# Own item orders for the two ends of two transformer stacks, and rounding steps of a quantised FFN moved from VectorE to ScalarE

## The diff under test

It gives `pre`, `first`, `last` and `post` their own orders, their own `FILL` and their own choice of queue for the stacking DMAs; `middle` keeps its own. In `first`, the values of sequence 0 are the first item and `center` of sequence 1 the second; in `pre`, the context's values stand directly behind the two first projections. A `pv` item now also waits for the values. In stage 5, the first rounding step of the sigmoid and of `up` goes from DVE's `tensor_scalar` to ScalarE's `Identity` with a bias, the order of DVE's steps follows, and six instead of three matmuls on constants stand between the weights' transposes and the projections. The long tables are cut; the items of `last` are reordered throughout.

```diff
+PRE_PLACES = {
+    'load': {('n0',): 0},
+    'proj': {(0, 0): 1, (0, 1): 2},
+    'vals': {(2,): 3},
+    'hi': {(0, 0): 4, (0, 1): 9},
+    'st': {(0, 0, 0): 5, (0, 0, 1): 12, (0, 0, 2): 16, (0, 0, 3): 6, (0, 0, 4): 8, (0, 0, 5): 7, (0, 1, 0): 14,
+        (0, 1, 1): 13, (0, 1, 2): 10, (0, 1, 3): 11, (0, 1, 4): 17, (0, 1, 5): 15},
+}
...
+FIRST_PLACES = {
+    'vals': {(0,): 0, (1,): 114, (2,): 379},
+    'center': {(0, 0): 328, (0, 1): 172, (0, 2): 305, (1, 0): 1, (1, 1): 281},
+    'score': {(0, 0, 0, 0): 2, (0, 0, 0, 1): 3, (0, 0, 0, 2): 4, (0, 0, 0, 3): 5, (0, 0, 0, 4): 6, (0, 0, 0, 5):
+        7, (0, 0, 0, 6): 8, (0, 0, 0, 7): 9, (0, 0, 1, 0): 10, (0, 0, 1, 1): 11, (0, 0, 1, 2): 14, (0, 0, 1, 3):
+        15, (0, 0, 1, 4): 16, (0, 0, 1, 5): 19, (0, 0, 1, 6): 21, (0, 0, 1, 7): 23, (0, 0, 2, 0): 26, (0, 0, 2,
...
+    'proj': {(0, 0): 344, (0, 1): 349, (0, 2): 185, (0, 3): 80, (1, 0): 46, (1, 1): 61, (1, 2): 293},
...
+LAST_PLACES = {
+    'score': {(0, 0, 0, 0): 0, (0, 0, 0, 1): 1, (0, 0, 0, 2): 2, (0, 0, 0, 3): 3, (0, 0, 0, 4): 4, (0, 0, 0, 5):
+        5, (0, 0, 0, 6): 7, (0, 0, 0, 7): 9, (0, 0, 1, 0): 11, (0, 0, 1, 1): 12, (0, 0, 1, 2): 14, (0, 0, 1, 3):
...
+POST_PLACES = {
+    'center': {(1, 2): 0},
+    'var': {(1, 2): 1},
+    'load': {('cout',): 5, ('ffn',): 8, ('n2',): 2},
+    'apply': {(1, 2): 3},
+    'f1': {(1, 0): 4, (1, 1): 6},
+    'f2': {(1,): 7},
+}
...
     first_norm = [(("center", b, 3), 1) for b in range(B)] + [(("gain", 0), 1)] + [(("var", b, 3), 1) for b in range(B)] \
         + [(("apply", 0, 0), 1)] + [(("apply", b, 3), 1) for b in range(B)]
-    return {"pre": first_norm + walk([rest]), "first": walk([own, pre]), "middle": walk([post, own, pre]),
-            "last": walk([post, own]), "post": walk([post])}
+    orders = {"pre": first_norm + walk([rest]), "first": walk([own, pre]), "middle": walk([post, own, pre]),
+              "last": walk([post, own]), "post": walk([post])}
+    for name, skipped, places in (("pre", len(first_norm), PRE_PLACES), ("first", 0, FIRST_PLACES), ("last", 0, LAST_PLACES),
+                                  ("post", 0, POST_PLACES)):
+        at = {(kind, *which): n for kind, all_of in places.items() for which, n in all_of.items()}
+        own = orders[name][skipped:]
+        assert {item for item, _ in own} == set(at) and sorted(at.values()) == list(range(len(own)))
+        orders[name][skipped:] = sorted(own, key=lambda x: at[x[0]])
+    return orders
 
 
 RING = {"s": 3, "e": 2}
...
-        ACT_STACKS = (("st", 0, 0, 0), ("st", 0, 1, 4), ("st", 1, 0, 0), ("st", 1, 0, 1), ("st", 1, 0, 4),
-                      ("st", 1, 1, 5), ("st", 1, 2, 0), ("st", 1, 2, 1))
-
-
-
-        FILL = {('center', 0, 2): 1, ('out', 0, 1): 1, ('out', 1, 1): 3, ('score', 0, 0, 0, 1): 1, ('score',
-                0, 0, 0, 2): 1, ('score', 0, 0, 0, 3): 1, ('score', 0, 0, 0, 4): 1, ('score', 0, 0, 0, 7): 1,
-                ('score', 0, 0, 1, 0): 1, ('score', 0, 0, 1, 4): 1, ('score', 1, 0, 0, 0): 1, ('score', 1, 0,
-                2, 1): 1, ('score', 1, 1, 0, 0): 2, ('var', 0, 2): 1}
+        ACT_STACKS = {"pre": (("st", 0, 0, 0), ("st", 0, 0, 1), ("st", 0, 0, 3), ("st", 0, 1, 0), ("st", 0, 1,
+                      1), ("st", 0, 1, 5)), "first": (("st", 0, 0, 0), ("st", 0, 1, 4), ("st", 0, 2, 0), ("st",
+                      1, 0, 3), ("st", 1, 0, 4), ("st", 1, 1, 0), ("st", 1, 1, 4), ("st", 1, 2, 1), ("st", 1, 2,
+                      3)), "middle": (("st", 0, 0, 0), ("st", 0, 1, 4), ("st", 1, 0, 0), ("st", 1, 0, 1), ("st",
+                      1, 0, 4), ("st", 1, 1, 5), ("st", 1, 2, 0), ("st", 1, 2, 1)), "last": (("st", 0, 2, 3),
+                      ("st", 1, 0, 2), ("st", 1, 0, 4), ("st", 1, 0, 5), ("st", 1, 1, 0), ("st", 1, 1, 5),
+                      ("st", 1, 2, 0), ("st", 1, 2, 1)), "post": ()}
+
+
+
+        FILL = {"pre": {}, "first": {("center", 1, 0): 3, ("score", 0, 0, 0, 0): 3, ("exp", 0, 0, 1, 0, 0): 1,
+                ("proj", 1, 2): 1, ("out", 0, 1): 1, ("var", 0, 2): 1, ("score", 1, 1, 0, 0): 2, ("proj", 0, 0):
+                1, ("out", 1, 1): 3}, "middle": {("center", 0, 2): 1, ("out", 0, 1): 1, ("out", 1, 1): 3,
+                ("score", 0, 0, 0, 1): 1, ("score", 0, 0, 0, 2): 1, ("score", 0, 0, 0, 3): 1, ("score", 0, 0, 0,
+                4): 1, ("score", 0, 0, 0, 7): 1, ("score", 0, 0, 1, 0): 1, ("score", 0, 0, 1, 4): 1, ("score",
+                1, 0, 0, 0): 1, ("score", 1, 0, 2, 1): 1, ("score", 1, 1, 0, 0): 2, ("var", 0, 2): 1}, "last":
+                {("score", 0, 0, 0, 1): 1, ("score", 0, 0, 0, 2): 1, ("score", 0, 0, 0, 3): 1, ("score", 0, 0,
+                0, 4): 1, ("score", 0, 0, 1, 0): 1, ("score", 0, 0, 1, 1): 1, ("score", 0, 0, 1, 4): 1,
+                ("score", 0, 0, 1, 6): 1, ("out", 0, 1): 2, ("var", 0, 2): 1, ("score", 1, 1, 0, 0): 2,
+                ("score", 1, 1, 2, 2): 1, ("exp", 1, 1, 1, 1, 0): 1, ("out", 1, 1): 3}, "post": {("center", 1,
+                2): 1, ("var", 1, 2): 1, ("f1", 1, 0): 2}}
 
         def stack_pe_items(pe, z, c):
             def fill(it, dst):
-                hold(pe, dst, FILL.get(it, 0))
...
 
             def pv(it):
                 _, b, a, g, kt = it
-                pe.wait_ge(e_free, z.after("e", ("exp", b, a, g, 1, kt), it))
+                ready = z.after("e", ("exp", b, a, g, 1, kt), it)
+                if g == 0 and kt == 0:
+                    ready = max(ready, z.after("e", ("vals", 2 if a else b), it))
+                pe.wait_ge(e_free, ready)
                 if g % 2 == 0 and kt == 0:
                     pe.wait_ge(v_free, z.ahead("evac", it))
                 slot = chunk_no(b, a, g, kt) % NPROB
...
+        PRODS5 = staggered("sig2", "prod", "max_prod")
         STEPS5 = [("max_x", 0), ("max_x", 1)] + scales("x") + [("x1", 0), ("x1", 1), ("x2", 0), ("x2", 1)] \
             + [("max_gate", i) for i in range(TILES5)] + scales("gate")[:1] + [("max_up", 0), ("max_up", 1)] \
             + scales("gate")[1:] + staggered("gate1", "gate2") + [("max_up", i) for i in range(2, TILES5)] \
-            + scales("up")[:1] + staggered("sig1", "sig2", "prod", "max_prod") + scales("prod")[:1] + scales("up")[1:] \
-            + [("up1", i) for i in range(TILES5)] + scales("prod")[1:] + [("whole", "prod")] \
+            + scales("up")[:1] + PRODS5[:6] + scales("up")[1:] + PRODS5[6:] + scales("prod") + [("whole", "prod")] \
             + staggered("prod1", "out", "max_out") + scales("out") + [("inv2", "out")] + staggered("out1", "out2")
...
-            hold(pe, bank(7), 3)
+            hold(pe, bank(7), 6)
...
             for i in range(TILES5):
-                act.wait_ge(s5["dve"], at5["dve"] + STEP5["up1", i])
+                act.wait_ge(s5["sigmoid"], at5["sigmoid"] + i + 1)
+                act.activation(tile5(sig5, i), tile5(sig5, i), ACT.Identity, bias=magic_on, scale=65536.0)\
+                   .then_inc(s5["sigmoid"], 1)
+            act.wait_ge(s5["dve"], at5["dve"] + STEP5["inv", "up"])
+            for i in range(TILES5):
+                act.activation(tile5(up5, i), tile5(up5, i), ACT.Identity, bias=magic_on, scale=inv5["up"])\
+                   .then_inc(s5["up_whole"], 1)
+            for i in range(TILES5):
+                act.wait_ge(s5["up_whole"], at5["up_whole"] + i + 1)
                 act.activation(tile5(up5, i), tile5(up5, i), ACT.Identity, bias=magic_off).then_inc(s5["up_whole"], 1)
...
-                elif kind == "sig1":
-                    ve.wait_ge(s5["sigmoid"], at5["sigmoid"] + i + 1)
-                    ve.tensor_scalar(sig, sig, 65536.0, MAGIC, ALU.mult, ALU.add).then_inc(s5["dve"], 1)
                 elif kind == "sig2":
-                    after(("sig1", i))
+                    ve.wait_ge(s5["sigmoid"], at5["sigmoid"] + TILES5 + i + 1)
                     ve.tensor_scalar(sig, sig, MAGIC, 65535.0, ALU.subtract, ALU.min).then_inc(s5["dve"], 1)
...
-                elif kind == "up1":
-                    after(("inv", "up"))
-                    ve.tensor_scalar(up, up, inv5["up"], MAGIC, ALU.mult, ALU.add).then_inc(s5["dve"], 1)
                 elif kind == "prod1":
                     after(("inv", "prod"))
                     ve.tensor_scalar(prod, prod, inv5["prod"], MAGIC, ALU.mult, ALU.add).then_inc(s5["dve"], 1)
                 elif kind == "out":
 
                     after(("prod1", i))
-                    ve.wait_ge(s5["up_whole"], at5["up_whole"] + i + 1)
+                    ve.wait_ge(s5["up_whole"], at5["up_whole"] + TILES5 + i + 1)
                     ve.scalar_tensor_tensor(prod, prod, MAGIC, up, ALU.subtract, ALU.mult).then_inc(s5["dve"], 1)
```

More of the change, by code:

```diff
@@ L140 @@
 }
+PRE_PLACES = {
[10 more added lines that the diff above has]
+    'score': {(0, 0, 0, 0): 2, (0, 0, 0, 1): 3, (0, 0, 0, 2): 4, (0, 0, 0, 3): 5, (0, 0, 0, 4): 6, (0, 0, 0, 5):
[15 rows of a table added]
+    'msplit': {(0, 0, 0): 12, (0, 0, 1): 25, (0, 0, 2): 44, (0, 0, 3): 85, (0, 1, 0): 230, (0, 1, 1): 240, (0,
```

(99 more changed lines are left out.)

## The computation

```python
# stages 4 and 6: B, L, D = 2, 512, 128; 16 heads of 8; context of 154 tokens; DFF = 512
for i in range(6):
    xn = _adaln(x, noise_emb, n1_w[i], n1_b[i])
    q, k, v = split(xn @ qkv_w[i].T)          # q and k get rotary positions
    x = x + _attn(q, k, v, src_mask).reshape(B, L, D) @ so_w[i].T
    xn = _adaln(x, noise_emb, n2_w[i], n2_b[i])
    q = _rope(xn @ cq_w[i].T); k = _rope(context @ ck_w[i].T); v = context @ cv_w[i].T
    x = x + _attn(q, k, v, ctx_mask).reshape(B, L, D) @ co_w[i].T
    xn = _adaln(x, noise_emb, n3_w[i], n3_b[i])
    h = gelu(xn @ f1_w[i].T + f1_b[i])
    x = x + (h @ f2_w[i].T + f2_b[i])

# stage 5: act_qdq rounds to 16 bits with one scale for the whole tensor (its largest magnitude)
x = act_qdq(x)
up = act_qdq(x @ lpbq_dequant(w_up).T)        # 1024 x 384
gate = act_qdq(x @ lpbq_dequant(w_gate).T)
sig = fixed_qdq_u16(jax.nn.sigmoid(gate))     # round(sig * 65536), clipped
gate = act_qdq(gate * sig)
o = act_qdq(gate * up)
return o @ lpbq_dequant(w_down).T
```

## The kernel as it stood

| | |
|---|---|
| median of 3 runs | 3218.59 us |
| the profiled execution, and its span | 3212.27 us, 3210.2 us |
| PE, DVE, ACT, POOL busy | 91%, 67%, 59%, 26% of the span |
| chain that ended last, by engine | PE 65%, DVE 14%, ACT 7%, SP's DMA queue 7%, issue 4% |
| stack in stage 4: first score matmuls, end | about 690 us, 1853 us |
| stage 5 | 1854 us to 1916 us |
| stack in stage 6: first score matmuls | 1940 us |
| matmuls of line 360 on the chain, 1943 to 1962 us | 7 pieces, 9.28 us |
| mean granted clock, 1940 to 1990 us, by 10 us | 0.63, 1.00, 0.66, 0.74, 0.92 |
| PE busy, 1940 to 1990 us, by 10 us | 7.20, 8.34, 9.57, 8.72, 9.77 us |
| DVE busy, 1940 to 1990 us, by 10 us | 4.36, 9.50, 6.73, 8.20, 9.03 us |

### Its profile

The page is one execution under the profiler, slowest core; times in us unless marked ns, Lnnn a source line. Parts: engine busy times, 40 slices in busy tenths (PEclk is TensorE's granted clock), DMA queues, the critical chain, the costliest instruction groups (busy, mean ns, idle before and its releaser), DMA issues.

```text
span 3210.2 us, 44948 instructions
## 1 busy us (share of the span) xinstructions
PE 2926.8 (91%) x15719; PEld 1035.3 (32%) x15719; DVE 2160.2 (67%) x3813; ACT 1889.8 (59%) x2677; POOL 823.8 (26%) x1327
## 2 busy tenths in 40 slices
PE   7898999979999999999999867999999999999988
PEld 3474444322322323222232222232322323232236
DVE  4316887649586785967668377768586776858634
ACT  5533444437667584775858533857667584766742
POOL 0003555532322222222213102223222222232211
PEclk9999999989999999999999978999999999999999
DMA  1101000001111111111101001011111111111130
GB/s 47 60 1 27 1 1 1 12 22 43 36 34 32 34 46 39 39 34 44 36 30 51 26 9 40 24 39 50 40 32 35 43 33 39 47 35 38 33 132 7
DMA packets 125506, 110.10 MB, mean 34 GB/s; under 512 B 49978, under 2 KB 116068, under 8 KB 125284
## 3 DMA queue, kind: packets, MB, share of 16 engines
q1 hardware_dynamic: 111460, 94.65, 9.8%
q10 hardware_dynamic: 13824, 12.59, 1.3%
HBM read 41.96 MB, written 0.52 MB: 13 GB/s over the span
## 4 chain that ended last, share of the span: by engine, by line
PE 65%; DVE 14%; ACT 7%; SPq 7%; issue 4%; DMA 2%; POOL 1%; ACTq 0%; DVEq 0%; POOLq 0%
PE ps L533 9%; SPq L437 6%; PE ps L471 6%; PE ps L360 5%; PE ps L504 4%; DVE arena L816 4%; PE ps L602 4%; PE ps L645 3%; ACT arena L686 3%; PE ps L661 3%; PE ps L1531 3%; PE ps L1519 3%; PE ps L479 2%; DMA arena<-arena 2%; PE ps L554 2%
## 5 line engine op out<-in xcount | busy, mean ns | idle before, releaser
L816 DVE TENSOR_REDUCE arena<-ps 128x1 f32<-128x512 f32 x1536 | 961.8, 683 | 100.2 <-PE ps L471 87.6
L686 ACT ACTIVATE arena<-ps 128x1024 f32<-128x1024 f32 x960 | 931.7, 1022 | 133.2 <-PE ps L504 127.4
L533 PE MATMUL ps<-arena 128*32 128x512 f32 x3840 | 507.4, 610 | 0.0
L471 PE MATMUL ps<-arena 49*128 49x512 bf16 x1536 | 373.0, 389 | 82.9 <-issue 36.6
L504 PE MATMUL ps<-arena 52*128 52x512 bf16 x1920 | 352.6, 387 | 27.6 <-ACT arena L686 21.0
L818 DVE TENSOR_REDUCE arena<-ps 128x3 f32<-128x462 f32 (+1 forms) x576 | 305.9, 580 | 88.5 <-PE ps L479 80.4
L913 POOL TENSOR_TENSOR arena<-arena,zeros 128x16 bf16<-128x16 f32 x192 | 42.6, 222 | 1184.3 <-DVE arena L816 792.1
L360 PE MATMUL ps<-consts 128*128 128x512 f32 x536 | 281.0, 630 | 24.3 <-DVE arena L2123 23.7
L471 PEld LDWEIGHTS ps<-arena 49*128 49x128 bf16 x1536 | 101.2, 93 | 483.5 <-DVE arena L816 366.7
L504 PEld LDWEIGHTS ps<-arena 52*128 52x128 bf16 x1920 | 90.9, 94 | 315.9 <-ACT arena L686 180.7
L1596 ACT ACTIVATE arena<-ps 128x1024 f32<-128x1024 f32 x96 | 98.1, 1022 | 156.3 <-DVE ps L1681 153.0
(11 more groups left out here) (385 smaller groups left out, 4265.3 us busy)
## 6 DMA issues: line engine op xcount, KB each, us to landing
arena<-arena SPq DMA_DIRECT2D x672, 64.0 KB
arena<-we_dram SPq DMA_DIRECT2D x24, 578.5 KB, 8.1
arena<-arena ACTq DMA_DIRECT2D x192, 64.0 KB
w<-weights_dram SPq DMA_DIRECT2D x26, 320.0 KB, 3.1
w<-weights_dram SPq DMA_DIRECT2D x13, 512.0 KB, 4.2
arena<-arena SPq DMA_DIRECT2D x384, 6.0 KB
arena<-arena SPq DMA_DIRECT2D x288, 19.2 KB
w<-weights_dram SPq DMA_DIRECT2D x39, 128.0 KB, 2.2
```

What stands on the lines that cost most here:

```text
L471: pe.matmul(s_bank(slot + r), qst[b][rows, idx, P * qt:P * (qt + 1)], kst[b][rows, idx, :], start=True, stop=True).then_inc(s_full, 1)
L533: mm = pe.matmul(bank(7)[32 * j:32 * j + 32, :], v, prob[:, slot, j, :], start=(g % 2 == 0 and kt == 0), stop=(a == 0 and g % 2 == 1 and k ...
L686: act.activation(prob[:, chunk_no(b, a, g, kt) % NPROB, 2 * p:2 * p + 2, :], e_bank(slot).rearrange("p (j n) -> p j n", j=2), ACT.Exp, sca ...
L816: op = ve.tensor_reduce(nmax[:, g % 2, r, n:n + 1], s_bank(slot + r), AX.X, ALU.max, negate=True)
```

## Measured

The changed kernel took 3201.09 us (median of 16 runs, 3189.19 to 3218.54), the kernel before 3218.27 us in its 16 runs (3206.91 to 3225.53): 17.2 us less by the medians. The profiled execution of the changed kernel lies near the upper end of these, at 3214.13 us. So the two traces are compared stage by stage, and not by their spans.

A forecast was written before the change was run, and what follows sets the result against it. Stacking DMAs, mostly SyncE's issues, were taken to bound the stacks' starts, and VectorE stage 5. The sum 3218.6 - 24 (both stacks) - 3 (stage 5) = 3192, adjusted for gains given back, gave 3196 us, range 3178 to 3212.

The forecast's parts named there:

- 12 us for each stack: Stack start, first layer and stack end together: 12 us less per stack, 24 for both.
- 4 us taken off: Gains given back at the next layer's start: the summed 3192 us becomes a forecast of 3196 us.
- First layers: Behind each stack's first scores: 5 of 9 us of matmuls on constants back, 2 more from sequence 1's earlier norm and projections.
- the larger term: First layers: line 360's matmuls on constants, 9.28 us on the chain, mostly moved ahead of scores; 5 us expected back.
- The strongest counter-case: First layer's start: TensorE stays at half clock, up to 25 us more per stack, about 3240 us; chance of slower 0.05.
- Stacking issues: Each stack's start: six of twelve stacking items on ScalarE's queue, not two; some five issues leave the chain, about 3 us.
- Last layers: Each stack's end: sequence 1's attention thins out, its chain to FFN is serial; a new order saves about 2 us.
- Stage 5: VectorE's chain: twelve roundings, 4.4 us, go to ScalarE; GpSimd's largest-product reduction shows, about 1 us; net 3 us less.

The follow-up runs named there:

- the orders alone: The changed kernel with the stage 5 part taken out, so stage 5 as before: 3210.81 us (11 runs), ratio 0.9953 (0.9930 to 0.9976) to the kernel before.

## Looking back

### Why the prediction was right, and where its terms were off

The prediction was 3196 us, 22 us less; 3201 us was measured, 17 us less and inside its range. Its sum was 12 us for each stack and 3 us for stage 5, less 4 us taken off. By the traces a stack gave about 5 us and stage 5 7.2 us, of which 5.5 by the change. So the time came out in the range partly by luck: the stacks were counted too high, and stage 5, counted too low, and the 4 us taken off made up for part of it.

The main cause of the measured outcome is shown in two places. The first layer of each stack fell from 190 to 185 us in the main because seven matmuls on constants, whose results nothing uses, left the front of its scores: with the old ones put back in the new order the first layers took 195.2 and 191.4 us and the whole kernel 0.9986 of the kernel before, and most of that time was lost ahead of sequence 1's norm, where the seven stand. Over all profiles the first layers took 189.4 to 191.8 us with the old orders and 183.5 to 188.8 with the new ones and the new matmuls on constants. And stage 5 fell from 62.1 to 54.9 us by two steps: rounding steps went from VectorE to ScalarE (3.8 us), and three more matmuls on constants ran ahead of its projections (1.4 us: without them these took 8.55 us, with them 7.12). Put into the kernel before by itself, the stage 5 part took the same 54.9 us and the whole 0.9956 of the time before.

- **First layers: 7 us each predicted, 4.3 and 4.7 us measured.** The mechanism of the larger term was right, the whole too large. The prediction had 9.28 us of such matmuls on the chain, expected 5 of them back, as VectorE's row maxima of the scores follow close behind, and 2 us more from sequence 1's earlier norm. The 5 us are about what was measured; the 2 us are not to be seen. The norm did come earlier, 29.9 us behind the second stack's first maximum instead of 36.6, but with the old matmuls put back in the new order it came at 34.8 us (in the first stack 29.5, 35.5 and 36.0), and the layers were no shorter than before. Now VectorE runs its maxima without a gap (20.00 of 20 us between 1940 and 1960), which leaves nothing to save there, and TensorE, which waits for its banks, stays at half clock there. The strongest counter-case, a half clock without those matmuls that makes the kernel slower, did come to pass in its clock: 0.50 for those 20 us, where 0.63 and 1.00 had been granted in 1940 to 1960 us before. It cost little where the maxima set the pace, and something behind them: eight matmuls of probabilities with values took 1.86 us at 1961 us and 0.99 us at 1971 us.
- **Stacking issues, the DMA issues that lay out q and k for the scores: 3 us per stack predicted, nothing measured.** This is the step that failed: "some five issues leave the chain, about 3 us per stack". They left it, three instead of eleven of SyncE's in the second stack; from the first stacking issue to the first score it is 12.2 us (1923.50 to 1935.74) instead of 15.8 (1927.01 to 1942.80). But that stretch starts later, and the second stack's first score comes 20.9 us behind its first projection instead of 20.5. In the profiles that have the context's values where the change puts them or where they were before, and where the first projections took 3.70 us, the first score came 19.6 to 19.8 us behind their start with the old orders and 19.3 to 19.9 with the new; where the projections took 5.40 us, 20.5 and 20.8 to 21.9. ScalarE works its list in order, and the context's values now stand ahead of the first part of q; that part came 8.04 us behind the first projection's start (1914.80 to 1922.84), and 4.06 us before (1922.29 to 1926.35). The second part now follows four of ScalarE's own issues, at 11.4 us instead of 7.7. With the values behind the first part it came after 3.9 us, and the scores 2.2 us earlier. The last landing also took 3.76 us instead of 2.26, and 3.4 to 3.9 us wherever it stands on the chain with the new queues, against 2.2 to 2.3 with the old ones. The Trainium skill, "DMA: Bandwidth & Descriptors", section "Issuing engines are not separate DMA queues", says that DMAs started from several engines run on the same DMA engines, and that only the time to initiate them is saved. The trace agrees: from the first issue to the end of the last on the chain 4.0 us were saved (10.9 to 6.8 us), and its landing took 1.5 us more.
- **Last layers: 2 us each predicted, 0.4 and 0.8 us in the two profiled executions.** In all profiles, those with the old order took 206.1 to 211.3 us and those with the new one 203.3 to 208.7 us. The direction holds; a size finer than 1 to 3 us can't be read from them.
- **Stage 5: 3 us predicted, 7.2 us measured.** Twelve rounding steps, 4.4 us of VectorE's time, were to leave it, and about 1 us of a reduction on GpSimd was to show in their place. The roundings did what was said: from VectorE's first step on the sigmoids to its first product rounding it took 14.5 us before (1882.01 to 1896.53) and 10.7 us after (1880.03 to 1890.74), 3.8 us less. GpSimd's reduction, now exposed, takes 0.9 us of the 10.7 (1889.88 to 1890.74, scale steps included), about the 1 us that was said. What the prediction passed over is the projections: the three added matmuls on constants were not costed. With three instead of six the sixteen projection matmuls took 8.55 us, with six 7.12. The last 1.7 us are in the last projections, 7.11 us before and 5.42 us after; with the old stage 5 behind the new orders they took 5.42 us as well, and with the new stage 5 and the context's values one place later 7.11, so they can't be called a gain of the change. The Trainium skill, "TensorE: Matmul & The Clock Gate", Part 1, says that the throttled clock is the default state and that activity releases it. For these projections the trace agrees, with the 1.4 us; in the first layers' 20 us at a granted 0.50 it does not show it, as TensorE counts as busy for 10.00 of 10 us there.

The terms as measured in the two profiled executions, 2 x (4.5 for the first layer + 0.6 for the last - 0.3 for the start) + 5.5 for stage 5, give 15 us, as the ratio does. That they agree so well is partly luck: the stage 5 part alone gave 14 us and the orders alone 15 us by their ratios, with intervals of about 5 and 7 us to either side. Together that is 29 us, where both parts in one kernel gave 15; the runs do not show why, and so the stretches in the traces, not the whole times, carry the account.

### What to carry to other kernels

Matmuls on constants paid here where TensorE waited anyway and its next matmuls followed at once (1.4 us in stage 5); six of them with 6.6 us of waiting behind them did not keep the clock up; on the chain they cost time, and where the engine behind TensorE set the pace here, a half clock cost less than they did. When issues are spread to a second engine's queue, that engine's in-order list has to be followed too: what it does ahead of its first output, and what it does behind its own issues, moved the start here by as much as the issues had saved (the first issue came 4.0 us later, the stretch from there to the first score was 3.6 us shorter). And an ordering change in a kernel of 3200 us is better judged by the stretches that it touches than by one execution's total.

### What the runs showed that was not expected

Stage 7, in which no instruction changed, has two durations: 109.4 to 110.4 us in five profiles (the kernel before, with the stage 5 part alone, with the context's values at the end of the preparation, with three matmuls on constants in stage 5, with the values behind the first part of q) and 122.0 to 122.1 us in three (the changed kernel, the orders alone, the old matmuls on constants put back), at mean granted clocks of 0.96 to 0.98 and of 0.87. The two forms are alike for some 50 us and then part. In the next 10 us the kernel before is granted 0.66 on the mean, and 1.00 from there on; the changed kernel is granted 0.83, then 0.71, and then 0.50 for 20 us, with TensorE counted as busy throughout. From the changed kernel by stretch:

```profile
3160.00:3170.00 10.00, 10.00 (x50) 10.00 (x50) 1.47 (x4) 2.79 (x12) 0.00 (x0) 0.50 0.01 2
3170.00:3180.00 10.00, 10.00 (x50) 10.00 (x50) 2.86 (x6) 1.97 (x8) 0.00 (x0) 0.50 0.00 1
3180.00:3190.00 10.00, 10.00 (x76) 8.69 (x77) 3.57 (x8) 2.79 (x12) 0.00 (x0) 0.94 0.01 2
```

These 12 us are more than the 9.6 us that the orders gain in the two traces, and they are the largest part of why the profiled execution of the changed kernel was no faster than that of the kernel before. What chooses between the two was not found. All three longer ones have the new orders, but so have three of the five shorter ones; whether the change makes the longer form more frequent stays open.
